# Moving a unit's row maxima in one transfer, and taking the second unit's turn later in its cycle

## What was changed

The three transfers of 16 rows each, one for each bf16 part, become one of 48 rows; the two waits that count them are changed to match. In the cycle of the second unit's turn the turn now stands after the second scores tile and no longer after the first, ScalarE copies its rows after the second exponential and no longer after the first, and the filler of that cycle (a projection of queries in four parts, one behind each quarter of the cycle) is done in two parts behind the third quarter and two behind the fourth.

```diff
--- before.py
+++ after.py
@@ -511,10 +511,8 @@
             def move_maxima(u):
 
                 sp.wait_ge(nm_rows, u + 1)
-                n = REP * TB
-                for a in range(NPART):
-                    sp.dma_start(QS[ROWS + a:ROWS + a + 1, u % SLOTS, :, :].rearrange("a j (b t) -> a (j b) t", b=TB),
-                                 NMR[a * n:(a + 1) * n, u % 2, :]).then_inc(nm_in, 16)
+                sp.dma_start(QS[ROWS:NROW, u % SLOTS, :, :].rearrange("a j (b t) -> a (j b) t", b=TB),
+                             NMR[0:NPART * REP * TB, u % 2, :]).then_inc(nm_in, 16)
 
             def store(b):
                 sp.wait_ge(out_ready, b + 1)
@@ -750,7 +748,7 @@
             def turn_rows(u):
                 act.wait_ge(nm_turned, rows_turned(u))
                 if u >= 3:
-                    act.wait_ge(nm_in, 16 * NPART * (u - 2))
+                    act.wait_ge(nm_in, 16 * (u - 2))
                 rows = slice(0, NPART * REP * TB)
                 nc.scalar.activation(NMR[rows, u % 2, :], PS[rows, MISC_BANK["rows", u, 0], 0:P], ACT.Copy)\
                     .then_inc(nm_rows, 1)
@@ -874,7 +872,7 @@
                     act.wait_ge(scores, e + 1)
                     nc.scalar.activation(PB[:, cyc % NP_BUF, k, :], PS[:, score_bank(e), :], ACT.Exp, scale=SCALE)\
                         .then_inc(probs, 1)
-                    if k == 0 and cyc == rows_cycle(1) + 1:
+                    if k == 1 and cyc == rows_cycle(1) + 1:
                         turn_rows(1)
                     kind, b, _ = FILL.get(cyc - 2, ("", 0, 0))
                     if k == 0 and kind == "WO":
@@ -1388,15 +1386,20 @@
                 if cyc == 0:
                     rows_moved()
                 elif cyc == FIRST[u]:
-                    pe.wait_ge(nm_in, 16 * NPART * u)
+                    pe.wait_ge(nm_in, 16 * u)
                 for j, lot in enumerate(chunks_of_cycle(cyc)):
                     for n in lot:
                         chunk_scores(n)
                     if j < len(pieces(cyc)):
                         piece_scores(cyc, j)
-                    if cyc == rows_cycle(1) + 1 and j == 0:
-                        turn_maxima(1)
-                    filler(cyc, j)
+                    if cyc == rows_cycle(1) + 1:
+
+                        if j == 1:
+                            turn_maxima(1)
+                        for part in range(2 * (j - 2), 2 * (j - 1)) if j >= 2 else ():
+                            filler(cyc, part)
+                    else:
+                        filler(cyc, j)
                 if cyc:
                     accumulate(cyc - 1)
                 if cyc in ROWS_AT and ROWS_AT[cyc] > 1:
```

## What the kernel has to compute

```python
scores = jnp.einsum('bhqd,bhkd->bhqk', q, k)
scores = jnp.where(causal[None, None], -jnp.inf, scores)
weights = jax.nn.softmax(scores * (1.0 / HD ** 0.5), axis=-1)
ctx = jnp.einsum('bhqk,bhkd->bhqd', weights, v)
...
x = _layernorm(x + _L0_attn_ref(x, L0_attn_Wq, L0_attn_Wkv, L0_attn_Wo, L0_attn_bo), axis=-1)
x = _layernorm(x + _L0_ffn_ref(x, L0_ffn_lora_A, L0_ffn_lora_B, L0_ffn_W, L0_ffn_bias, L0_ffn_lora_weights), axis=-1)
```

## Baseline

| | before |
|---|---|
| time, median of 3 runs | 338.3 us |
| profiled execution | 338.45 us |
| its span in the profile | 336.7 us |
| PE busy | 321.9 us (96%) |
| DVE busy | 256.6 us (76%) |
| ACT busy | 217.4 us (65%) |
| POOL busy | 137.5 us (41%) |
| granted TensorE clock, mean | 0.997 |
| rows' transfers (L516) | 45, 0.50 to 0.60 us each on the queue |
| rows' transfers, issue to landing | 1.7 / 1.8 / 4.6 us (least, median, most) |

### Profiler output for the unedited kernel

How to read it: one execution, slowest core, us unless ns; L and a number is a source line. 1 busy time by engine, 2 the same in 40 slices (tenths; PEclk the granted TensorE clock), 3 DMA queues, 4 the chain that set the end, 5 groups by cost and what they waited for, 6 DMA issues and landing times.

```text
span 336.7 us, 7257 instructions
## 1 busy us (share of the span) xinstructions
PE 321.9 (96%) x2491; PEld 170.8 (51%) x2491; DVE 256.6 (76%) x787; ACT 217.4 (65%) x420; POOL 137.5 (41%) x270
## 2 busy tenths in 40 slices
PE   8999979999999999999999999999999999999992
PEld 3676444455454344454544544544544434558882
DVE  3557978988889989888889889888886961047664
ACT  4754737665657786858757668478584786952431
POOL 8845325554446596347122122212141122321553
PEclk9999999999999999999999999999999999999998
DMA  6786498643245120010010100000000000000002
GB/s 203 280 171 152 137 178 264 195 136 117 60 142 159 44 56 1 3 47 4 3 55 25 49 3 1 2 31 3 3 0 3 32 2 1 2 32 2 2 31 93
DMA packets 16643, 22.96 MB, mean 68 GB/s; under 512 B 3232, under 2 KB 10560, under 8 KB 16608
## 3 DMA queue, kind: packets, MB, share of 16 engines
q1 hardware_dynamic: 16608, 22.51, 23.4%
HBM read 16.29 MB, written 6.03 MB: 66 GB/s over the span
## 4 chain that ended last, share of the span: by engine, by line
PE 72%; DVE 6%; DMA 6%; ACT 5%; issue 4%; POOL 3%; SPq 3%; POOLq 0%; DVEq 0%; ACTq 0%
PE PS L1361 18%; PE PS L1216 17%; PE PS L1156 15%; PE PS L1383 15%; ACT PB L875 3%; PE PS L1287 2%; PE PS L1279 2%; DMA scr_q<-parts 2%; DVE scrap L938 2%; DVE MX L931 2%; DMA X<-in_L_attn_x_turned_dram 1%; DMA QS<-NMR 1%; SPq L494 1%; POOL parts L586 1%; PE PS L1170 1%
## 5 line engine op out<-in xcount | busy, mean ns | idle before, releaser
L875 ACT ACTIVATE PB<-PS 128x512 f32<-128x512 f32 x288 | 155.5, 604 | 57.8 <-PE PS L1383 56.6
L938 DVE CUSTOM_DVE_ANT_0 scrap<-PS,mask 128x128 bf16<-128x128 f32 (+3 forms) x256 | 111.5, 486 | 16.5 <-PE PS L1156 15.9
L1156 PE MATMUL PS<-KS,QS 96*128 96x512 bf16 (+3 forms) x384 | 108.0, 329 | 2.1 <-DVE MX L931 1.0
L1383 PE MATMUL PS<-QS,KS 99*128 99x512 bf16 x288 | 106.3, 382 | 1.3 <-DMA QS<-NMR 0.9
L931 DVE TENSOR_REDUCE MX<-PS 128x1 f32<-128x512 f32 x128 | 81.9, 683 | 12.7 <-PE PS L1156 12.0
L707 POOL TENSOR_SCALAR_AFFINE_SELECT PB<-PB 128x256 f32<-128x256 f32 (+1 forms) x96 | 46.0, 483 | 102.6 <-ACT PB L875 99.6
L1361 PE MATMUL PS<-PB,VX 128*32 128x256 f32 (+1 forms) x1280 | 78.8, 364 | 0.6 <-ACT PB L875 0.3
L1156 PEld LDWEIGHTS PS<-KS,QS 96*128 96x128 bf16 x384 | 32.9, 98 | 49.5 <-issue 13.6
L1361 PEld LDWEIGHTS PS<-PB,VX 128*32 128x32 f32 x1280 | 33.5, 109 | 40.3 <-issue 17.5
L1216 PE MATMUL PS<-XT,WQ 128*128 128x512 f32 x144 | 45.4, 440 | 0.6 <-ACT NMR L755 0.4
L1383 PEld LDWEIGHTS PS<-QS,KS 99*128 99x128 bf16 x288 | 27.6, 98 | 30.7 <-ACT PB L875 7.6
(11 more groups left out here) (100 smaller groups left out, 263.4 us busy)
## 6 DMA issues: line engine op xcount, KB each, us to landing
scr_q<-parts SPq DMA_DIRECT2D x8, 384.0 KB, 4.0
QS<-scr_q SPq DMA_DIRECT2D x15, 192.0 KB, 3.0
X<-in_L_attn_x_turned_dram SPq DMA_DIRECT2D x8, 256.0 KB, 6.2
X<-in_L_attn_x_dram SPq DMA_DIRECT2D x8, 256.0 KB, 2.7
out_dram<-TC SPq DMA_DIRECT2D x8, 256.0 KB, 2.0
QS<-scr_q SPq DMA_DIRECT2D x15, 128.0 KB, 3.0
RAW<-in_L_attn_Wo_dram SPq DMA_DIRECT2D x2, 512.0 KB, 5.4
RAW<-in_L_ffn_W_dram SPq DMA_DIRECT2D x2, 512.0 KB, 4.4
```

The lines of the kernel that those rows point to most:

```text
L875: nc.scalar.activation(PB[:, cyc % NP_BUF, k, :], PS[:, score_bank(e), :], ACT.Exp, scale=SCALE)\
L938: last = nc.vector.tensor_tensor_reduce(out=scrap[:, n % 2, (j - j0) * width:(j - j0 + 1) * width], in0=bank[:, j - j0, :], in1=mask[:, HT ...
L1156: last = nc.tensor.matmul(PS[:, CHUNK_BANK[n], k * width:(k + 1) * width], QS[0:ROWS, u % SLOTS, j, qb * P:(qb + 1) * P], KS[0:ROWS, g, k0 ...
L1383: nc.tensor.matmul(PS[:, score_bank(e), :], KS[0:NROW, u % G, kb * P:(kb + 1) * P], QS[0:NROW, u % SLOTS, heads[0]:heads[-1] + 1, s * HQ + ...
```

## Timing with the edit

Run time stayed within half a per cent, down by 0.28%.

The changed kernel takes 337.53 us (median of 18 runs, 336.92 to 338.15) against 338.29 us before (18 runs, 338.02 to 338.82). The ratio is 0.9972 with a 95% interval of 0.9965 to 0.9979: faster by 0.21% to 0.35%, about 0.7 to 1.2 us.

What follows compares the result with a forecast made beforehand. TensorE was taken to bound the kernel nearly everywhere. Rows landing 0.6 to 0.8 us sooner at the second unit's start were to gain 0.65 us, at most 1.3 us, giving 337.6 us, range 336.9 to 338.5 us.

Steps and rivals of the forecast that it cites:

- The gain is made at one stop: Start of second unit: rows landing sooner gain 0.65 us, at most 1.3 us, mostly lasting; other fourteen units bring nothing.
- A transfer lands 4.5 to 4.7 us after its issue: Second unit's rows: issued near 45.05 us instead of 45.70 us, they land at 49.55 to 49.75 us, 0.6 to 0.8 us sooner.
- TensorE reaches the boundary: Start of second unit: TensorE there about 0.35 us sooner, near 49.1 us, still waiting some 0.5 us for the rows.
- The rows' copying comes later: Ahead of the second unit: rows copied behind the second exponential, about 44.75 us instead of 43.51 us, delaying the single issue.
- The rows land behind the key loads: Sync queue before the second unit: each rows' transfer lands about 4.5 us after its own issue, behind the key traffic.
- The other side: Second unit: 48-row transfer takes say 6 us, landing at 51.05 us, kernel 339.0 us; slower by over 0.2%: chance 0.13.

Runs made afterwards that it cites:

- idle transfers ahead: Kernel before, old order, second unit's rows in a single transfer behind three transfers of zeros to spare DRAM: 337.67 us against 338.43 us.
- idle transfer behind: Kernel before, old order, single transfer in the second unit, then a 16-row transfer of zeros that TensorE also awaits: 338.06 us against 338.43 us.

## Review

### Why the time came out as predicted, and for another reason

The forecast was 337.6 us, from 336.9 to 338.5 us, with the gain made at the start of the second unit alone. The measured median is 337.53 us. Place and size hold; two steps on the way do not, and that the size came out right by a step that fails is luck.

- **The gain is made at one stop, at the second unit, and lasts.** It holds. TensorE's idle time behind the rows fell from 0.92 to 0.23 us, the way from the finished maxima (VectorE's last reduction for the second unit) to the second unit's first scores from 8.65 to 7.97 us, and the rest of the kernel stayed at 286.3 us. With the single transfer in the second unit alone, and three in the other fourteen, the kernel took 337.50 us against 338.53 us.
- **A transfer lands 4.5 to 4.7 us after its issue, so issuing the last rows 0.65 us sooner brings them 0.65 us sooner.** This step fails. The last issue did move sooner, and the size came out nearly the same, but not by that cause. Six transfers in the second unit, the last issued 2.16 us later than before, landed no later, and the kernel took 338.23 us against 338.53 us. A single transfer in the second unit, held back behind three transfers of zeros that nothing waits for, took 3.59 us from issue to landing, and the kernel 337.67 us against 338.43 us. The 4.6 us of before was time spent behind the key loads (the six loads of keys ahead of the rows on the queue) plus a wait for one late DMA engine, read as if it belonged to the transfer. The three values behind the median of 4.5 us, 4.50, 4.09 and 4.64 us, end at the 16th, 32nd and 48th event of a semaphore that all three transfers raise, so they don't tell when each transfer landed.
- **The main cause is the number of DMA engines that the rows' transfer runs on.** Before, three transfers ran on 16 engines each; 45 of their 48 completion events were there at 49.49 us, and the last three, by their number one for each, at 49.98, 50.16 and 50.34 us, and TensorE waited for these. The single transfer has 3 destination rows as its outer dimension and runs on 3 engines, which the late one is not among: its three events came within 0.03 us. The late engine was there in the changed kernel's execution too: the next transfer over 16 engines, a load of the output weights, had 15 events by 50.13 us and the last at 50.87 us. With the single transfer and the old order, a key load issued ahead of the rows was complete 0.59 us behind them (49.88 against 49.29 us), for one late event. In one execution that had both kinds, three transfers over 16 engines had 45 of 48 events by 48.55 us and the last at 49.70 us, and the single one, issued behind them, was complete at 48.44 us. Counted from the end of the key loads' issue, the three transfers would have landed after 5.09 us without the late engine, and the single one landed after 5.11 to 5.43 us, so having fewer issues gave next to nothing. That this holds in every execution is inferred from one profile of each kernel. The timed runs agree with it, but they don't show the late engine's share by themselves: the interval of the transfer held back is 0.9960 to 1.0003, and with the single transfer and an added wait for one over 16 engines the kernel took 338.06 us against 338.43 us (0.9973 to 1.0007).
- **TensorE reaches the boundary (the second unit's start) 0.35 us sooner by the new order.** It fails: 7.73 us after the finished maxima before, 7.74 us now. The 0.36 us behind the copied rows became 0.35 us behind VectorE, which frees the banks of the chunks at its own pace. With the new order and three transfers the kernel took 338.61 us against 338.53 us (ratio 0.9987 to 1.0021). With the single transfer and the old order it took 337.70 us against 338.53 us, a ratio of 0.9976 beside the 0.9972 of the whole change. I took two idle times of two engines for time on one path without asking what TensorE would wait for next.
- **The rows' copying comes later, near 44.75 us, and delays the issue.** The copying began at 44.16 us, 2.88 us after the finished maxima against 1.77 us before, and it set the issue at 44.44 us, 0.67 us behind the key loads' issue. It cost nothing that the times show (337.53 us with the later copying, 337.70 us with the single transfer and the old order), since the rows stand behind the key loads anyway.
- **The rows land behind the key loads.** It holds. With the key loads issued behind the second unit's rows, these were there by 46.85 us and the stop at the second unit was gone. But the traffic that the key loads had pushed back then held the third unit's rows for 7.85 us, TensorE stood for 3.71 us and worked at the 1.2 GHz level up to 69.9 us, and the kernel took 342.95 us against 338.25 us.
- **The other side, a single transfer that takes 6 us to land.** It didn't come: 4.76 us. That fewer engines are slower for the same rows was not measured by itself; four such transfers of 12 rows came 0.2 us apart, while the late engine cost 0.85 us before.

What is left open is why one engine is late. Every profile has one 16 KB packet of the instruction queue near this time, beginning at 46.52 us and taking 1.70 us before. Roughly, where it came later the lateness came later too: in the changed kernel the packet began at 46.85 us, the last key load had no late event and the load of the output weights behind the rows had one; with four transfers of 12 rows it began at 47.86 us, and the first late event was the one at 51.84 us; with the key loads issued behind the rows it began at 44.38 us, and the rows' own transfers had late events at 46.44 us and after. But the rows of the profile don't name the engine that served the packet. It is a candidate and not shown. Nor do the runs say why the late engine was never among the 3 of the single transfer.

### What to carry to other kernels

The time from issue to landing, taken from a busy stretch, is no property of the transfer: look at when its single completion events come, and whether the last one stands apart. A small transfer that a critical wait hangs on may be better off on few DMA engines than on all 16, since it is complete only when the slowest of them is; that holds only as long as the slow engine is not one of the few. And traffic moved out of the way of one wait lands in the way of the next: check the same wait one unit on.

### What the runs showed of the hardware

- The shape of a transfer decides how many DMA engines it runs on, and its packets show it: 3 rows by 16 blocks from 48 rows, 51 packets on 3 engines; one row by 16 blocks, 32 packets on 16 engines; one row by 8 blocks, 8 completion events on 8 engines.
- A transfer over 3 engines was complete 1.26 us ahead of three over 16 that were issued up to 1.48 us ahead of it on the same queue; it was 0.11 us ahead of their 45th event of 48.
- On the queue, the transfer of 48 rows took longer to issue than one of 16: 0.86 us against 0.60 us at the second unit.
- In all four executions that had small transfers over 16 engines behind the key loads, one engine was late: the last event came 0.85, 0.88, 1.15 and 0.71 us behind the last event of the others (before, new order alone, idle transfers ahead, idle transfer behind). In the new order alone two of the three transfers had a late event, in the others every one.
- With the key loads issued behind the rows TensorE stood idle from 60.4 to 64.1 us, and its granted clock was 0.50, the 1.2 GHz level, from 63.0 to 69.9 us.
